# Products in granules of three by 512 columns, one s buffer, other row shifts and contiguous sums in a two-layer interaction kernel

## The diff under test

- A unit is now formed, multiplied and counted in granules of up to three products by 512 columns, in rings of 5 (units) and 3 (high, low) granules in place of 4 and 2 slots of 2x1024.
- New row shifts for layer 0: its 7 products are all plain, and x needs 69 rows in DRAM instead of 87, written by 3 DMAs instead of 5. Layer 1 has 9 split products of 20, so a half still has 18 plain and 9 split products.
- s has one buffer instead of one for each half; its tiles are loaded in two groups as they fall free.
- ScalarE takes layer 0's result in two instructions (hidden, direct) and writes the direct rows with the dims innermost; the direct rows of the two halves are stacked on partitions (layer 0) or laid side by side (layer 1), so that VectorE sums each tile in two reductions over contiguous dims (128x1024 and 128x2048), both in the even half's layer 1, in place of four.
- The transposes of the next tile stand ahead of layer 0 of the odd half (in the first tile behind the first step of layer 1). SyncE computes addresses ahead of its waits, and its order follows.

```diff
-SHIFT_BASE_STEP = [(0, 0), (35, 5), (4, 22), (0, 5), (28, 0)]
+SHIFT_BASE_STEP = [(9, 1), (24, 1), (18, 2), (24, 3), (4, 3)]
+X_ORDER = (0, 2, 1, 3, 4)
-X_WRITES = 2 * 2 + 1
+X_WRITES = 3
-UNITS0 = [[(0, 2), (1, 2)], [(1, 4), (2, 4)], [(3, 4)], [(0, 1), (0, 3)]]
-UNITS1 = [[(k, j), (k, j + 1)] for k in range(RX) for j in range(0, RY, 2)]
-SPLIT_AT0, SPLIT_AT1 = (2,), (1, 3, 6, 8)
+UNITS0 = [[(0, 2)], [(0, 3), (1, 3), (2, 3)], [(0, 4), (1, 4), (2, 4)]]
+UNITS1 = [[(0, 0), (1, 0), (2, 0)], [(0, 1), (1, 1), (2, 1)], [(0, 2), (1, 2), (2, 2)], [(0, 3), (1, 3), (2, 3)],
+          [(3, 0), (3, 1), (3, 2)], [(4, 0), (4, 1), (4, 2)], [(3, 3), (4, 3)]]
+SPLIT_AT0, SPLIT_AT1 = (), (1, 3, 5)
+MOST = 3
+S_FREE = ((1, 0, 2), NBANK * 4), ((4, 3), NBANK * 7)
-NUNIT, NSPLIT = 4, 2
+NUNIT, NSPLIT = 5, 3
...
-        s_tiles = sb("s_tiles", [P, HALVES, RX, COLS])
+        s_tiles = sb("s_tiles", [P, RX, COLS])
-        unit_ring = sb("unit_ring", [P, NUNIT, 2, COLS])
-        high_ring = sb("high_ring", [P, NSPLIT, 2, COLS], F32R)
+        unit_ring = sb("unit_ring", [P, NUNIT, MOST, BANK])
+        high_ring = sb("high_ring", [P, NSPLIT, MOST, BANK], F32R)
...
             def load_x(i, h, last_use=None):
-                for j in (2, 0, 1, 4, 3):
-                    sp.dma_start(x_tiles[:, j, :], x_view(i, h, j)).then_inc(x_loaded[j], 16)
+                for j in X_ORDER:
+                    sp.dma_start(x_tiles[:, j, :], views[j]).then_inc(x_loaded[j], 16)
+            def load_s(i, h, done=None, turn=None):
+                views = [s_view(i, h, k) for k in range(RX)]
+                for ks, formed in S_FREE:
+                    if turn is not None:
+                        sp.wait_ge(units_formed, before(done, turn).units + formed)
+                    for k in ks:
+                        sp.dma_start(s_tiles[:, k, :], views[k]).then_inc(s_loaded[k], 16)
...
-            def plain(acc, unit, weights, order, slot, rows, first, last):
+            def plain(acc, unit, q, weights, order, slot, rows, first, last):
                 for n, pair in enumerate(unit):
-                    for q in range(NBANK):
-                        cols = slice(q * BANK, (q + 1) * BANK)
-                        mm = nc.tensor.matmul(acc[:, cols], weights[:, order.index(pair), :],
-                                              unit_ring[0:rows, slot, n, cols],
-                                              start=(first and n == 0), stop=(last and n == len(unit) - 1))
+                    mm = nc.tensor.matmul(acc[:, q * BANK:(q + 1) * BANK], weights[:, order.index(pair), :],
+                                          unit_ring[0:rows, slot, n, :],
+                                          start=(first and n == 0), stop=(last and n == len(unit) - 1))
                 mm.then_inc(plains_used, 1)
...
+            layer0_odd(0)
+            layer1_even(0, hook=lambda: next_x(1, 1, 16 * F))
+            layer0_even(0)
+            layer1_odd(0)
             with pe.Fori(0, (TILES - EMBS) // EMBS) as turn:
                 for n in range(EMBS):
-                    tile(turn * EMBS + (n + 1), emb[n], gathered[n], (turn + 2) * (16 * F))
+                    i = turn * EMBS + (n + 1)
+                    next_x(i + 1, n, (turn + 2) * (16 * F))
+                    layer0_odd(i)
+                    layer1_even(i)
+                    layer0_even(i)
+                    layer1_odd(i)
...
+                nc.scalar.activation(hidden[:], ps_0[0:H1, :], ACT.Relu, bias=b0_sb[0:H1]).then_inc(hidden_ready, 1)
+                nc.scalar.activation(direct0[h * H1:(h + 1) * H1, :].rearrange("p (b d) -> p d b", d=DH), ps_0[H1:P, :].rearrange("p (d b) -> p d b", d=DH),
+                                     ACT.Relu, bias=b0_sb[H1:P]).then_inc(l0_evacuated, 1)
...
-                nc.scalar.activation(l1_cols, ps_1[:], ACT.Relu, bias=b1_sb[:]).then_inc(l1_evacuated, 1)
+                nc.scalar.activation(direct1[:].rearrange("p h c -> p (h c)").rearrange("p (b d) -> p d b", d=D)[:, h * DH:(h + 1) * DH, :], ps_1[:].rearrange("p (d b) -> p d b", d=DH),
+                                     ACT.Relu, bias=b1_sb[:]).then_inc(l1_evacuated, 1)
...
-                nc.vector.tensor_reduce(result, rows.rearrange("p d b -> p b d"), AX_X, ALU.add).then_inc(done, 1)
+            def sum0(i):
+                dve.wait_ge(l0_evacuated, i * HALVES + 2)
+                nc.vector.tensor_reduce(direct0_sums[:, bass.ds(i * P, P)],
+                                        direct0[:].rearrange("p (b d) -> p b d", d=DH), AX_X,
+                                        ALU.add).then_inc(sums0, 1)
+            def sum1(i):
+                dve.wait_ge(l1_evacuated, i * HALVES + 3)
+                nc.vector.tensor_reduce(feat_a[:, bass.ds(i * P, P)],
+                                        direct1[:].rearrange("p h c -> p (h c)").rearrange("p (b d) -> p b d", d=D),
+                                        AX_X, ALU.add).then_inc(sums1, 1)
```

More of the change, by code:

```diff
@@ L103, in size, with split_granules @@
     splits = sum(split is not None for split, _ in steps)
-    return Count(len(steps) + splits, len(steps), splits)
+    return Count(*(NBANK * n for n in (len(steps) + splits, len(steps), splits)))
 def kinds(steps):
-    return [split for first, _ in steps for split in ((False,) if first is None else (True, False))]
+    return [split for first, _ in steps for split in ((False,) if first is None else (True, False))
+            for _ in range(NBANK)]
 def plus(*counts):
     return Count(*(sum(column) for column in zip(*counts)))
-def split_units(steps):
+def split_granules(steps):
     found, formed = [], 0
@@ L120, in split_units @@
         if split is not None:
-            found.append((formed + 1, split))
-        formed += 1 if split is None else 2
+            found += [(formed + q + 1, split, q) for q in range(NBANK)]
+        formed += NBANK if split is None else 2 * NBANK
     return found
@@ L214, in interaction_kernel @@
[L214 to L225, removed]
+        units_flat, highs_flat, lows_flat = (ring[:].rearrange("p g n c -> p (g n c)")
+                                             for ring in (unit_ring, high_ring, low_ring))
+        w0_plain_in = units_flat[0:P0, 0:2 * len(PLAIN0) * OUT].rearrange("p (o n c) -> p o n c", o=2, c=OUT)
@@ new lines, in interaction_kernel @@
+        assert ALL.splits % NSPLIT == 0
+        WT1, FEAT = MOST * BANK, MOST * BANK + 2 * BANK
+        wt1_high, wt1_low = (flat[:, 0:2 * HID1].rearrange("p (a c) -> p a c", c=HID1)
+                             for flat in (highs_flat, lows_flat))
+        feat_high, feat_low = (flat[:, WT1:FEAT].rearrange("p (a c) -> p a c", c=BANK)
+                               for flat in (highs_flat, lows_flat))
+        h1_high, h1_low = (flat[:, FEAT:FEAT + M1 * BANK].rearrange("p (m c) -> p m c", c=BANK)
+                           for flat in (highs_flat, lows_flat))
@@ L251, in interaction_kernel @@
         x_loaded = [sem(f"x_loaded{j}") for j in range(NX)]
-        s_loaded = [[sem(f"s_loaded{h}_{k}") for k in range(RX)] for h in range(HALVES)]
+        s_loaded = [sem(f"s_loaded{k}") for k in range(RX)]
         t_loaded = [[sem(f"t_loaded{h}_{j}") for j in range(RY)] for h in range(HALVES)]
@@ L314, in write_x, with to @@
             def write_x(i):
+                def to(line, count, lines=P):
+                    return x_dram[i, line:line + (count - 1) * P + lines].rearrange("(t p) b -> p t b", p=lines)
+                whole, again = to(0, PIECES - 1), to(XD, AGAIN)
+                last = to((PIECES - 1) * P, 1, LAST_PIECE)
                 sp.wait_ge(x_staged, i + 1)
[L318 to L325, removed]
+                sp.dma_start(whole, x_stage[:, 0:PIECES - 1, :]).then_inc(x_written, 16)
+                sp.dma_start(last, x_stage[0:LAST_PIECE, PIECES - 1:PIECES, :]).then_inc(x_written, 16)
+                sp.dma_start(again, x_stage[:, 0:AGAIN, :]).then_inc(x_written, 16)
             def load_x(i, h, last_use=None):
                 written = i * (16 * X_WRITES) + 16 * X_WRITES
+                views = [x_view(i, h, j) for j in range(NX)]
                 if last_use is not None:
@@ L358, in _, with tile @@
             load_t(0, 0)
-            load_s(0, 1)
             write_y(0, 1)
             load_t(0, 1)
-            with sp.Fori(0, TILES - 1) as i:
+            def tile(i, first=False):
                 write_x(i + 1)
                 load_x(i + 1, 0, before(i, L1_EVEN).units)
-                load_s(i + 1, 0, before(i, L1_EVEN))
+                if not first:
+                    write_y(i, 1)
+                    load_t(i, 1)
+                load_s(i, 1, i, L1_EVEN)
+                load_x(i + 1, 1, before(i, L1_ODD).units)
                 write_y(i + 1, 0)
                 load_t(i + 1, 0)
[L369 to L374, removed]
+                load_s(i + 1, 0, i, L1_ODD)
+            tile(0, first=True)
+            with sp.Fori(1, TILES - 1) as i:
+                tile(i)
```

(146 more changed lines are left out.)

195 lines of the change are left out of this document (84 added, 111 removed).

## The computation

```python
# B, F, D = 2048, 39, 16; L0 = L1 = 128; H1 = 64
e = jnp.stack([tbl_f[ids[:, f]] for f in range(39)], axis=1)      # (2048, 39, 16), f32
def _cin_layer(h, h0, W, b):
    z = jnp.einsum('bhd,bmd->bhmd', h, h0)
    z = z.reshape(z.shape[0], -1, z.shape[-1])
    return jax.nn.relu(jnp.einsum('oc,bcd->bod', W, z) + b[None, :, None])
y0 = _cin_layer(e, e, W0, b0)                                     # W0 (128, 39*39)
next_hidden, direct0 = y0[:, :64, :], y0[:, 64:, :]
direct1 = _cin_layer(next_hidden, e, W1, b1)                      # W1 (128, 64*39)
z = jnp.sum(jnp.concatenate([direct0, direct1], axis=1), axis=-1)
h = jnp.concatenate([z, dense_ctx], axis=1)
h = jnp.maximum(h @ W_top1 + b_top1, 0.0)
h = jnp.maximum(h @ W_top2 + b_top2, 0.0)
y = h @ W_top3
```

## Where the time went without the edit

| | |
|---|---|
| time, median of 3 (range) | 1583.62 us (1583.28 to 1584.4) |
| profiled execution: time, span | 1585.52 us, 1583.7 us |
| TensorE matmul busy | 1468.9 us (93%) |
| VectorE busy | 1430.1 us (90%) |
| ... of it 64 sums over the dims (four for each tile) | 129.2 us |
| GpSimd busy | 1158.2 us (73%) |
| ScalarE busy | 394.1 us (25%) |
| DMA | 257.54 MB, mean 163 GB/s |
| VectorE waits for x_tiles over the span | 87.1 us, the longest 58.5 |

### Profiler output for the unedited kernel

One profiled execution on the slowest core, in us unless ns is written; L12 is line 12 of the kernel. 1 busy time (PEld: TensorE's weight loads), 2 busy tenths in 40 slices (PEclk: granted clock), 3 DMA queues, 4 the chain that ended last, 5 costly groups with the idle time before them and its releaser, 6 DMA issues.

```text
span 1583.7 us, 13928 instructions
## 1 busy us (share of the span) xinstructions
PE 1468.9 (93%) x4320; PEld 804.6 (51%) x4320; DVE 1430.1 (90%) x707; ACT 394.1 (25%) x309; POOL 1158.2 (73%) x643
## 2 busy tenths in 40 slices
PE   0069999999999999999999999999999999999999
PEld 0035555555555555555555555555555455555565
DVE  1068999999999999999999999999999999999972
ACT  0012222222222222222212222222212222222244
POOL 7788888888888888888888888888888888100000
PEclk9989999999999999999999999999999999999999
DMA  2588758676787758776787868676777768666300
GB/s 66 112 213 211 174 152 194 164 182 160 200 190 180 190 148 193 171 171 162 198 191 183 186 158 194 162 179 165 186 190 180 190 144 191 161 165 169 80 0 1
DMA packets 112522, 257.54 MB, mean 163 GB/s; under 512 B 19691, under 2 KB 54224, under 8 KB 112485
## 3 DMA queue, kind: packets, MB, share of 16 engines
q1 hardware_dynamic: 92054, 251.84, 63.6%
q0 software_dynamic: 20448, 5.45, 3.7%
HBM read 236.50 MB, written 20.72 MB: 162 GB/s over the span
## 4 chain that ended last, share of the span: by engine, by line
DVE 27%; PE 26%; DMA 20%; issue 15%; SPq 8%; POOL 2%; ACT 1%; DVEq 0%; ACTq 0%; POOLq 0%
DVE unit_ring L701 23%; PE ps L418 17%; DMA x_tiles<-x_rows 11%; DMA x_rows<-x_stage 6%; PE ps L429 5%; SPq L334 3%; SPq L320 3%; DMA y_rows<-l_out 2%; POOL emb L387 2%; SPq L350 2%; DVE low_ring L741 2%; DVE l_out L780 2%; ACT l_out L583 1%; PE ps L492 1%; PE ps L493 0%
## 5 line engine op out<-in xcount | busy, mean ns | idle before, releaser
L387 POOL DMA_INDIRECT emb<-in_tbl,ids_ring x624 | 1148.9, 1841 | 190.2 <-issue 190.2
L418 PE MATMUL ps<-unit_ring,w_sb 128*128 128x512 f32 (+1 forms) x2304 | 1029.5, 598 | 46.5 <-DVE unit_ring L701 43.3
L701 DVE TENSOR_TENSOR unit_ring<-s_tiles,t_tiles 128x2048 f32<-128x2048 f32 x320 | 717.1, 2285 | 12.8 <-PE ps L418 7.8
L418 PEld LDWEIGHTS ps<-unit_ring,w_sb 128*128 128x128 f32 (+1 forms) x2304 | 432.5, 191 | 558.1 <-issue 490.6
L570 ACT ACTIVATE high_ring<-unit_ring 128x2048 fp32r<-128x2048 f32 (+1 forms) x160 | 279.0, 1744 | 869.3 <-DVE unit_ring L701 869.1
L741 DVE TENSOR_TENSOR low_ring<-unit_ring,high_ring 128x2048 fp32r<-128x2048 f32 (+1 forms) x160 | 331.4, 2071 | 2.5 <-ACT high_ring L570 2.5
L701 DVE TENSOR_TENSOR unit_ring<-x_tiles 117x2048 f32<-117x2048 f32 (+1 forms) x128 | 252.9, 2020 | 87.4 <-DMA x_tiles<-x_rows 87.1
L429 PE MATMUL ps<-high_ring,w_high 128*128 128x512 f32 (+1 forms) x576 | 243.2, 503 | 0.0
L429 PE MATMUL ps<-high_ring,w_low 128*128 128x512 f32 (+1 forms) x576 | 179.3, 393 | 0.0
L429 PE MATMUL ps<-low_ring,w_high 128*128 128x512 f32 (+1 forms) x576 | 177.9, 390 | 0.0
L429 PEld LDWEIGHTS ps<-high_ring,w_high 128*128 128x128 f32 (+1 forms) x576 | 109.1, 189 | 86.8 <-issue 76.4
(11 more groups left out here) (40 smaller groups left out, 184.8 us busy)
## 6 DMA issues: line engine op xcount, KB each, us to landing
s_tiles<-x_rows SPq DMA_DIRECT2D x160, 512.0 KB, 16.1
x_tiles<-x_rows SPq DMA_DIRECT2D x160, 468.0 KB
t_tiles<-y_rows SPq DMA_DIRECT2D x128, 512.0 KB, 7.7
emb<-in_tbl,ids_ring POOLq DMA_INDIRECT x624, 7.1
x_rows<-x_stage SPq DMA_DIRECT2D x32, 256.0 KB, 7.9
y_rows<-l_out SPq DMA_DIRECT2D x32, 256.0 KB, 3.0
x_rows<-x_stage SPq DMA_DIRECT2D x16, 128.0 KB, 7.1
x_rows<-x_stage SPq DMA_DIRECT2D x32, 56.0 KB, 7.6
```

The costliest lines, as they stand in the source:

```text
L387: nc.gpsimd.indirect_dma_start(out=emb[i % EMBS][:, f * D:(f + 1) * D], out_offset=None, in_=tables[f], in_offset=bass.IndirectOffsetOnAxi ...
L418: mm = nc.tensor.matmul(acc[:, cols], weights[:, order.index(pair), :], unit_ring[0:rows, slot, n, cols], start=(first and n == 0), stop=( ...
L701: nc.vector.tensor_tensor(out[:, 0:len(unit), :], operand(left, [a for a, _ in unit]), operand(right, [b for _, b in unit]), ALU.mult).the ...
```

## Expected

The prediction took TensorE, at 87.0 us a tile, to bound the kernel once VectorE was relieved. 1583.6 - 26 (tiles) - 8 (start) + 5 (given back) = 1555 us, range 1543 to 1574.

## Timing with the edit

The kernel now needs 0.5% less time.

The kernel after takes 1576.27 us (median of 9 runs, 1575.67 to 1580.42) against 1583.62 us before (median of 9, 1582.66 to 1587.61): ratio 0.995, 95% interval 0.9938 to 0.9963. That is 7.4 us less where 28.6 were forecast; the time lies above the range. The two profiled executions are further apart than the medians: spans of 1573.6 and 1583.7 us.

A forecast was written before the change was run, and what follows sets the result against it.

The forecast's parts named there:

- TensorE alone sets the pace: In the tiles: VectorE falls to 84 to 86.5 us, below TensorE's 87.0; 14 tiles x 1.9 = 26 us less.
- The 1.3 us that it added for the finer cutting: VectorE, each tile: 52 multiplies and subtractions instead of 34, some 0.1 us each beyond size, add about 1.3 us.
- The start, forecast -8 us: Before tile 1: layer 1's first unit fills TensorE's 9.55 us gather wait, and x takes fewer writes; 8 us less.
- GpSimd, held to be a rival limit: Gathers paced by VectorE's multiplies could stall TensorE; at about 1.7 us, tile 75, only first tiles may wait; no chance given.
- 5 us given back for the single s buffer and the wait at tile 1: An allowance of 5 us added to the time for the single s buffer and the wait at tile 1.
- The feared case: s tiles, loaded only once free, come 2 to 3 us late in 32 halves, costing some 80 us: 1630; no separate chance.

## Review

### Why the prediction was wrong

**What came of the change.** The kernel gained 7.4 us by the medians, 10.1 between the two profiled executions. The gain was made at the start: tile 1 began at 188.1 instead of 200.3 us, while each of the next fourteen tiles took 89.15 instead of 89.21 us, and the last tile with the head took 3 us more. That a lead at the start lasts to the end agrees with a run of the old kernel: moving one set of transposes in its first tile let tile 1 begin 4.1 us earlier, and the kernel took 1581.3 us beside 1586.2 (ratio 0.9963, interval 0.9943 to 0.9984). Between its two traces the tiles differed as well, by 4.8 us, so the size of what lasts is known only to within some microseconds.

**The step that failed: "TensorE alone sets the pace", 26 us.** The prediction compared sums for a whole tile: VectorE falls to 84 to 86.5 us, TensorE's own work is 87.0, hence the period is 87.0. Both sizes were right: VectorE was busy for 84.3 us of a tile, and TensorE's floor measured 87.03 us with the sums left out. The conclusion was wrong, because the lighter engine can only save up what the rings between them hold. At the moment when the unit ring was last full ahead of the sums, TensorE had 11.8 us of work before it needed the next granule. The change had put both sums, 3.3 us, behind that moment in the same layer, so that VectorE needed 12.2 us and then again more than it had. TensorE lost some 2.2 us in every even half, 0.54 and 1.07 us in two waits for VectorE and the rest in slower matmuls behind them, and nothing in the odd one, while VectorE, ahead of the sums, waited for ring slots: 72.8 us over the span. One average of 84.3 of 87 us hid both.

This is shown, not only argued. With the sums one step earlier in the same layer and nothing else moved in the tiles, the tile took 87.06 us and the kernel 1550.7. With the sums left out the tile was no shorter (87.03 us). With one granule less in the ring and the sums where the change puts them, the wait behind the first sum grew from 0.54 to 3.11 us, and the kernel took 1644.7 us. So the main cause of the missing gain is where the sums stand against a ring of five granules; neither the finer cutting into granules nor VectorE's load by itself explains it. Whether a deeper ring would cure it as well was not tried.

**Smaller slips, which cost the forecast little.** It counted 34 multiplies and subtractions a tile in the old kernel. The groups of its trace give 38 (448 and 160 over 16 tiles), and the two rows of the multiply give 0.16 us for each rather than 0.1. The 1.3 us that it added for the finer cutting was near the measured 0.9 (82.5 instead of 81.6 us a tile).

**The start, forecast -8 us, was -12.2.** The mechanism was in part another. The prediction had layer 1's first unit fill TensorE's wait of 9.55 us for the second tile's gather. With the transposes put back ahead of layer 1 the kernel took 1578.3 us against 1576.3, and the intervals overlap. The wait was then 0.24 us, though TensorE came some 3.4 us later there than in the trace of the kernel after; at that trace's pace the wait would have been up to 3.7 us, as an estimate. So by that estimate at least 5.9 of the 9.55 us went in another way. The last gather was issued earlier, as these rows of the old trace and the new one show:

```profile
112.05 2.89 POOL L387 DMA_INDIRECT emb<-in_tbl,ids_ring  x1 [0.30 <-issue]
```
```profile
106.21 1.37 POOL L401 DMA_INDIRECT emb<-in_tbl,ids_ring  x1 [0.30 <-issue]
```

And x arrived sooner: VectorE's first multiply began at 68.3 instead of 74.9 us, and TensorE's first product at 69.2 instead of 77.3. TensorE's clock had a part too. In the old trace the 24 matmuls ahead of the wait took 12.31 us and the 16 behind it 8.59 (granted clocks 0.85 and 0.81), where like ones at full clock took 10.46 and 7.03, together 3.4 us more. In the new trace the clock was 1.00 from 98 us on. How the 12 us divide between gathers, fewer writes of x, the order of x's loads and the clock was not separated.

**GpSimd, held to be a rival limit, was relieved as said.** In the old kernel a gather took 1.90 us and 0.30 between, in step with multiplies 2.20 us apart. In the new one it takes 1.36 and 0.30, in step with multiplies 1.67 us apart, and 0.94 while VectorE rests or reduces. With the load of their ids the 39 gathers of a tile took 75.6 us (723.7 to 799.3) where 75 were forecast. The prediction gives no working for the 75, and 39 at its 1.7 us would be 66: in the trace some gathers took 2.27 us, in step with multiplies 2.57 us apart where VectorE waited for ring slots, and the first of a tile took 4.1. GpSimd's timeline in the kernel after, at a tile's end, where it then waits for the transposes:

```profile
796.32 1.36 POOL L401 DMA_INDIRECT emb<-in_tbl,ids_ring  x1 [0.30 <-issue]
797.99 1.36 POOL L401 DMA_INDIRECT emb<-in_tbl,ids_ring  x1 [0.31 <-issue]
812.87 0.57 POOL L414 DMA_DIRECT2D ids_ring<-in_ids  x1 [13.53 <-PE ps_x L424]
```

The Trainium skill's page "SBUF — State Buffer", section "Who interferes with whom", says that a VectorE instruction with two inputs in SBUF contends with a GpSimd instruction that reads SBUF. The gathers, whose indices lie in SBUF, agree: 0.94 us alone, 1.90 and 1.36 beside the two sizes of multiply. The same section infers that such multiplies leave the generation of descriptors alone. The trace shows the issue of an indirect DMA held up as a whole; whether by the reading of its indices or by its descriptors no run separates.

**5 us given back for the single s buffer and the wait at tile 1.** Neither came as such: the trace lists no wait of VectorE for s. The feared case, s tiles that come 2 to 3 us late in every half (1630 us), did not occur. Instead 3 us went in the last tile and head. Two waits there can be named: TensorE waits 2.15 us for ScalarE's result with the dims innermost, which takes 2.07 us instead of 1.11 (the like wait was 1.26 us before), and 1.37 us for a subtraction:

```profile
1483.91 10.57 PE L430 MATMUL ps<-unit_ring,w_sb 128*128 128x512 f32 x24 [2.15 <-ACT direct L641]
...
1509.23 0.50 PE L439 MATMUL ps<-high_ring,w_high 128*128 128x512 f32 x1 [1.37 <-DVE low_ring L792]
```

### What to carry to other kernels

Where two engines pass work through a ring, their loads per period set only a floor. Look in each stage for the moment when the ring was last full, and compare the work that the consumer then holds with all that the producer must do before its next delivery; work that nobody waits for belongs where the producer waits for slots. A producer that waits for slots and a consumer that waits for the producer, in one period, is the sign that such work stands in the wrong place.

### What the runs showed of the hardware

- The contiguous sum of 128x2048 took 2.28 us and that of 128x1024 1.21 us; the old sums over 1024 elements, strided, took 1.90 to 1.92 us, and those over 1152 elements 2.12. ScalarE's writing of 128x1024 with the dims innermost took 2.07 us against 1.11 in order.
- The issue of a gather took 0.94 us alone and otherwise ended 0.8 to 0.9 us behind the end of one of VectorE's multiplies or subtractions. In the kernel with shorter multiplies GpSimd was busy for 936.6 us with 624 gathers instead of 1148.9.
- One granule of 1536 columns less in the ring cost 68 us (1644.7 against 1576.3).
- TensorE's granted clock was at the lower of its two levels (0.50, 1.2 GHz) for 5.7 us behind a wait of 3.67 us near the end of the kernel with the sums one step earlier, and for some microseconds behind the wait of 3.11 us in ten of fourteen tiles with a ring of four granules. In the kernel after it was 1.00 over the tile from 812 us on, with its waits of 0.54 and 1.07 us.
